# One core, a graph layer with residual and layer norm: another order of the work on every engine, half-size z columns, other group, ring and slot counts

### Which function is being tuned?

```python
N, D, K, R = 100000, 256, 4, 16          # 125000 edges: 100000 loops, 25000 others, sorted by dst
ZU = einsum('nd,kdr->knr', x, U)
zs, zd = ZU[:, src, :], ZU[:, dst, :]
logits = (zs * zd).sum(-1) / sqrt(R)
alpha = softmax of logits over the edges of one dst, for each k
agg = segment_sum(alpha[..., None] * zs, dst)
ssa = einsum('k,knr,kdr->nd', softmax(head_w), agg, U)
Z_half = 0.5 * x + 0.5 * ssa
residual = Z_half - (Z_half @ Dmat.T) @ Dmat
out = layernorm(x + relu(Z_half + 0.5 * (residual @ Dmat) - 0.05))
```

### What was edited?

The program order is built anew. In a round, each of the four transpose groups of a chunk (E 0 to 3) now stands at another place between the dense steps, and one ScalarE normalisation of a row tile follows each of eight places. A chunk's z product (E 4), its elementwise product (E 5) and its logits (E 6) come one round after its transposes. The softmax phases of a group are spread over thirteen places. Groups have 5 chunks instead of 7, the ring has 10 entries instead of 11, the lag is 8 rounds instead of 9, and there are 59 rounds instead of 58.

Columns of z are laid out in halves: partitions 0 to 63 hold the first 256 slots of a chunk and 64 to 127 the second 256, with src and dst side by side, where before src had partitions 0 to 63 and dst 64 to 127, all 512 slots wide. With that the copy of dst's z to both halves (L594, with the matrix dup) is gone; the scan becomes two scans of 64x256 with a carry between them and an addition; the product with G2 has 64 rows per matmul instead of 128, and closes both of a chunk's accumulations in a phase of its own. The tables are loaded by six transfers per chunk instead of three.

Transposes of both parts share three PSUM banks, and y has three instead of two. The dense part has five slots for x instead of four, and as the ring's entries fall free at the end, pairs of them serve as up to five more. The last block stores only its new rows, and its normalisation is shared by ScalarE and VectorE. At the start, the transfers of dst come ahead of the others.

```diff
-XSLOTS = 4
+XSLOTS = 5
...
-GC = 7
-GROUPS = CHUNKS // GC
+GC = 5
+GROUPS = -(-CHUNKS // GC)
 GT = GC * CT
 GS = GT * P
 KT = K * GT
-assert GROUPS * GC == CHUNKS and KT <= P
-RING = 11
-LAG = 9
+LAST_GT = (CHUNKS - (GROUPS - 1) * GC) * CT
+assert KT <= P
+RING = 10
+LAG = 8
 XSB = 3
 TURN = GT + 1
+EXTRA = RING // 2
...
+    def load():
+        j = done["loaded"]
+        if j < NBLOCKS and free_at and free_at[0][0] <= done["step"]:
+            slot = free_at.popleft()[1]
+            before, number = held.get(slot, (None, 0))
+            places[j] = (slot, number, before)
+            held[slot] = (j, number + 1)
+            order.append(("L", j))
+            done["loaded"] = j + 1
...
+    def d(n=1, tiles_each=2):
+        for _ in range(n):
+            s = done["step"]
+            b, m = divmod(s, STEPS)
+            if s >= NSTEPS:
+                return
+            load()
+            if m == 3 and b:
+                order.append(("W", b - 1))
+                tiles.extend((b - 1, t) for t in range(BT))
+            order.append(("D", b, m))
+            done["step"] += 1
+            if m == 2 and b:
+                order.append(("V", b - 1))
+            normalise(tiles_each)
+            raise_count()
...
+    mid = []
+    for i in range(CHUNKS + LAG + 2):
+        p, z = i - LAG, i - 1
         if i % GC == 0 and i // GC < GROUPS:
             order.append(("N", i // GC))
-        if 0 <= p + 1 < CHUNKS:
+        if i >= 2 and ((i - 2) % GC == GC - 1 and i - 2 < CHUNKS or i - 2 == CHUNKS - 1):
+            g = (i - 2) // GC
+            mid = [[("M", g, 1), ("M", g, 2)], [], [("M", g, 3), ("M", g, 4)], [], [("M", g, 5), ("M", g, 6)],
+                   [("M", g, 7)], [("M", g, 8)], [], [("M", g, 9), ("M", g, 10)], [], [("M", g, 11), ("M", g, 12)], [],
+                   [("M", g, 13), ("T", g * GC)]]
...
+        def after():
+            normalise(1)
+            if mid:
+                order.extend(mid.pop(0))
+
+        def dense():
+            d(1, 0)
+
+        last = p - 1
+        q(0)
+        dense(); after(); q(11, last)
+        q(1); e(0); after(); q(12, last)
+        q(2); q(3); e(4, z); q(4)
+        dense(); after(); q(13, last); e(5, z)
+        e(1); after(); q(5)
+        dense(); after(); q(6)
+        if (i + 1) % GC == 0 and (i + 1) // GC <= GROUPS:
+            order.append(("M", (i + 1) // GC - 1, 0))
+        e(2); after()
+        if 0 <= p + 1 < CHUNKS and (p + 1) % GC:
             order.append(("T", p + 1))
-        m()
-        e(0); m(); d(); q(0); m(); e(1); m(); e(2); m(); d(); q(1); m(); e(3); m(); e(4); m(2)
-        q(2); d(); m(); e(5); m(); q(3); d(); m(); e(6); m(); q(4); m(9); q(5)
-    while True:
-        n = len(order)
+        dense(); after(); q(7); q(8); q(9)
+        e(6, z)
+        e(3); after(); q(10)
+        if CHUNKS - RING < p < CHUNKS and (p % 2 == 1 or p == CHUNKS - 1):
+            ring = (p % RING) // 2
+            free_at.append((done["step"], XSLOTS + ring))
+            held[XSLOTS + ring] = (("chunk", p), 0)
+    while done["step"] < NSTEPS:
         d()
-        if len(order) == n:
-            return order
-
-
-ORDER = schedule()
+    normalise(2 * BT)
+    order.append(("D", NBLOCKS, 0))
+    order.append(("V", NBLOCKS - 1))
+    order.append(("W", NBLOCKS - 1))
+    tiles.extend((NBLOCKS - 1, t) for t in range(BT))
+    for _ in range(BT // 2):
+        normalise(1)
+        normalise(1, "dve")
+    for k in range(done["raised"], NBLOCKS):
+        order.append(("G", k))
+    return order, places
...
-        XT_BANK, Y_BANK, ET_BANK, Z_BANK, M_BANK = (0, 1), (2, 3), (4, 5), 6, 7
+        T_BANK, Y_BANK, Z_BANK, M_BANK = (0, 1, 5), (2, 3, 4), 6, 7
...
+        def x_rows(slot):
+            if slot < XSLOTS:
+                return xs[slot][:, :, :]
+            r = 2 * (slot - XSLOTS)
+            return xdT[:, r:r + 2, :, :].rearrange("p r h n -> p (r h n)").rearrange("p (t d) -> p t d", t=BT)
...
             def load_x(b):
-                s = b % XSLOTS
-                if b >= XSLOTS:
-                    sp.wait_ge(out_done[s], 16 * (b // XSLOTS))
-                    sp.sem_inc(dense_done, 1)
-                sp.dma_start(xs[s][:, :, :], block_rows(x, b)).then_inc(x_in[s], 16)
+                s, _, held = PLACES[b]
+                if isinstance(held, tuple):
+                    sp.wait_ge(y_ps, Y["P", held[1], 1] + 1)
+                elif held is not None:
+                    sp.wait_ge(out_done[s], 16 * (PLACES[held][1] + 1))
+                sp.dma_start(x_rows(s), block_rows(x, b)).then_inc(x_in[s], 16)
 
             def store_x(b):
+                s = PLACES[b][0]
                 sp.wait_ge(normed, BT * (b + 1))
-                if b > NBLOCKS - XSLOTS:
-                    sp.wait_ge(out_done[(b - 1) % XSLOTS], 16 * ((b - 1) // XSLOTS + 1))
-                    sp.sem_inc(dense_done, 1)
-                sp.dma_start(block_rows(out, b), xs[b % XSLOTS][:, :, :]).then_inc(out_done[b % XSLOTS], 16)
+                skip = (b * BN - block_base(b)) // BT
+                sp.dma_start(block_rows(out, b)[skip:P, :, :], x_rows(s)[skip:P, :, :]).then_inc(out_done[s], 16)
+
+            def raise_count(b):
+                s, number, _ = PLACES[b]
+                sp.wait_ge(out_done[s], 16 * (number + 1))
+                sp.sem_inc(dense_done, 1)
 
             def load_tables(i):
                 par = i % 2
-                sp.wait_ge(tab_out, 48 * (i // GC + 1))
+                sp.wait_ge(tab_out, TAB_OUT[i // GC])
                 free(sp, agg_done, i - 1)
-                cols = slice(i * CHUNK, (i + 1) * CHUNK)
-                for a, rows in ((1, BC[par][0:F, :]), (2, BC[par][F:2 * F, :]), (0, Ac[par][0:F, :])):
-                    sp.dma_start(rows, tab[a, :, cols].unsqueeze(1).to_broadcast([K, R, CHUNK])).then_inc(tab_in[par], 16)
+                for a, rows in ((1, BC[par][:, 0, :]), (0, Ac[par][:, :]), (2, BC[par][:, 1, :])):
+                    for w in range(2):
+                        cols = slice(i * CHUNK + w * HC, i * CHUNK + (w + 1) * HC)
+                        sp.dma_start(rows[w * F:(w + 1) * F, :], tab[a, :, cols].unsqueeze(1).to_broadcast([K, R, HC])
+                                     ).then_inc(tab_in[par], 16)
...
                     free(pe, lg_sb, i)
                     for s in range(2):
                         for h in range(HALVES):
-                            mm = pe.matmul(ps[Z_BANK][s * F:(s + 1) * F, :], U_sb[:, h, :],
-                                           xdT[:, r, h, :] if s else xsT[:, h, :], start=h == 0, stop=h == HALVES - 1)
+                            for w in range(2):
+                                cols = slice(w * HC, (w + 1) * HC)
+                                mm = pe.matmul(ps[Z_BANK][w * F:(w + 1) * F, s * HC:(s + 1) * HC], U_sb[:, h, :],
+                                               xdT[:, r, h, cols] if s else xsT[i % 2][:, h, cols],
+                                               start=h == 0, stop=h == HALVES - 1)
                     mm.then_inc(z_ps, 1)
-                elif ph == 5:
-                    pe.wait_ge(z_sb, i + 1)
-                    pe.matmul(ps[Z_BANK][:, :], dup[F:2 * F, :], Zst[F:2 * F, r, :], start=True, stop=True).then_inc(zd_ps, 1)
-                else:
+                elif ph == 6:
                     pe.wait_ge(prod_done, i + 1)
-                    for u in range(CT):
-                        mm = pe.matmul(ps[Z_BANK][:, u * 2 * K:(u + 1) * 2 * K], prod[i % 2][:, u * P:(u + 1) * P], blk[:, :],
-                                       start=True, stop=True)
+                    for a in range(2):
+                        for c in range(2):
+                            mm = pe.matmul(ps[Z_BANK][:, a * K * CT + c:(a + 1) * K * CT:2], prod[:, a, c * P:(c + 1) * P],
+                                           blk[:, :], start=True, stop=True)
                     mm.then_inc(lg_ps, 1)
 
             def edge_gradient(i, w):
                 y = Y["P", i, w]
-                if w == 0:
-                    pe.wait_ge(agg_done, i + 1)
-                free(pe, h_done, y - 1)
+                free(pe, h_done, y - NY + 1)
                 for u in range(2):
                     cols = slice((2 * w + u) * P, (2 * w + u + 1) * P)
-                    o = ps[Y_BANK[y % 2]][:, u * D:(u + 1) * D]
                     for h in range(HALVES):
-                        pe.matmul(o, xdT[:, i % RING, h, cols], Mh[:, h, :], start=h == 0, stop=False)
-                    mm = pe.matmul(o, agg[i % 2][:, cols], G2[:, :], start=False, stop=True)
-                mm.then_inc(y_ps, 1)
+                        pe.matmul(ps[Y_BANK[y % NY]][:, u * D:(u + 1) * D], xdT[:, i % RING, h, cols], Mh[:, h, :],
+                                  start=u + h == 0, stop=False)
+
+            def sums_gradient(i):
+                pe.wait_ge(agg_done, i + 1)
+                for u in range(2):
+                    for w in range(2):
```

(225 more changed lines are left out.)

139 lines of the change are left out of this document (70 added, 69 removed).

### What does the profiler show before the change?

One profiled execution on the slowest core, in us unless ns is written; L12 is line 12 of the kernel. 1 busy time (PEld: TensorE's weight loads), 2 busy tenths in 40 slices (PEclk: granted clock), 3 DMA queues, 4 the chain that ended last, 5 costly groups with the idle time before them and its releaser, 6 DMA issues.

```text
span 1680.3 us, 23905 instructions
## 1 busy us (share of the span) xinstructions
PE 1479.9 (88%) x7712; PEld 1182.5 (70%) x7712; DVE 990.7 (59%) x3157; ACT 900.3 (54%) x1856; POOL 629.3 (37%) x669
## 2 busy tenths in 40 slices
PE   5599989989998999899979989998889989998994
PEld 4486767766776677677767766776777777877883
DVE  6564455556555655655565555555777666665773
ACT  1066564545555555455555545554555666665774
POOL 6356431331333333233323332323344434446322
PEclk7799999989999999999999999998999999999997
DMA  4076645663565565466646554556677788888774
GB/s 132 1 259 218 215 157 169 194 193 134 191 194 171 187 190 195 140 198 195 194 140 201 190 187 162 188 176 199 206 253 235 271 285 296 317 320 299 291 277 157
DMA packets 83145, 343.41 MB, mean 204 GB/s; under 512 B 15970, under 2 KB 19769, under 8 KB 57933
## 3 DMA queue, kind: packets, MB, share of 16 engines
q1 hardware_dynamic: 49324, 247.87, 43.6%
q0 software_dynamic: 33696, 94.01, 17.0%
HBM read 195.17 MB, written 149.68 MB: 205 GB/s over the span
## 4 chain that ended last, share of the span: by engine, by line
PE 65%; ACT 12%; DMA 9%; DVE 8%; issue 5%; POOL 0%; SPq 0%; ACTq 0%; POOLq 0%
PE bank L566 27%; PE bank L611 10%; PE bank L556 8%; PE bank L589 6%; PE bank L612 5%; DMA out<-xs 4%; ACT XD L754 4%; DMA xs<-in_x 4%; PE bank L582 3%; ACT xs L709 3%; PE bank L594 3%; DVE stats L906 3%; ACT xdT L719 2%; ACT xsT L719 1%; ACT xT L695 1%
## 5 line engine op out<-in xcount | busy, mean ns | idle before, releaser
L566 PE MATMUL bank<-Md,xT 128*128 128x256 f32 x3136 | 763.7, 388 | 23.0 <-ACT xT L695 15.2
L566 PEld LDWEIGHTS bank<-Md,xT 128*128 128x128 f32 x3136 | 579.6, 195 | 94.0 <-ACT xT L695 22.1
L901 DVE SCALAR_TENSOR_TENSOR xs<-bank,xs 128x512 f32<-128x512 f32 x392 | 270.8, 691 | 399.9 <-PE bank L566 399.2
L695 ACT ACTIVATE xT<-bank 128x512 f32<-128x512 f32 x392 | 230.0, 589 | 335.3 <-PE bank L556 335.2
L709 ACT ACTIVATE xs<-xs,nmr,rstd 128x256 f32<-128x256 f32 x784 | 404.9, 593 | 1.3 <-DVE nmr L923 1.3
L479 POOL DMA_INDIRECT XD<-in_x,dst_idx x196 | 187.3, 956 | 561.0 <-DMA outc<-XD 512.8
L906 DVE BATCH_NORM_STATS2 stats<-xs 128x6 f32<-128x256 f32 x784 | 282.1, 402 | 0.0
L556 PE MATMUL bank<-ident,xs 128*128 128x128 f32 x1568 | 245.8, 281 | 25.2 <-DMA xs<-in_x 21.6
L556 PEld LDWEIGHTS bank<-ident,xs 128*128 128x128 f32 x1568 | 191.1, 144 | 98.7 <-issue 44.7
L472 POOL DMA_INDIRECT XS<-in_x,src_idx x196 | 185.9, 949 | 135.4 <-issue 57.6
L611 PE MATMUL bank<-Mh,xdT 128*128 128x256 f32 x784 | 206.3, 386 | 0.4 <-DVE agg L1013 0.4
(11 more groups left out here) (169 smaller groups left out, 1152.7 us busy)
## 6 DMA issues: line engine op xcount, KB each, us to landing
xs<-in_x SPq DMA_DIRECT2D x98, 1024.0 KB, 9.2
out<-xs SPq DMA_DIRECT2D x98, 1024.0 KB, 4.1
outc<-XD SPq DMA_DIRECT2D x38, 512.0 KB, 2.9
XS<-outc POOLq DMA_DIRECT2D x38, 512.0 KB, 5.6
BC<-tab SPq DMA_DIRECT2D x98, 128.0 KB
Ac<-tab SPq DMA_DIRECT2D x49, 128.0 KB
XS<-in_x,src_idx POOLq DMA_INDIRECT x196, 3.7
XD<-in_x,dst_idx POOLq DMA_INDIRECT x196, 5.6
```

Of the source, the lines that this page charges most:

```text
L566: mm = pe.matmul(ps[Y_BANK[y % 2]][:, u * D:(u + 1) * D], xT[n % XT][:, u, h, :], Md[:, h, :], start=h == 0, stop=h == HALVES - 1)
L695: act.activation(xT[n % XT][:, :, :, :].rearrange("p u h n -> p (u h n)"), ps[XT_BANK[n % 2]][:, :], ACT.Copy).then_inc(xt_sb, 1)
L901: dve.scalar_tensor_tensor(pair, ps[Y_BANK[y % 2]][:, :], ETA * LAM, pair, ALU.max, ALU.add).then_inc(h_done, 1)
```

### How long did it take before?

| | us |
|---|---|
| median of three runs | 1681.17 |
| the profiled execution's own time | 1682.13 |
| its span | 1680.3 |
| TensorE (PE) busy | 1479.9 (88%) |
| VectorE busy | 990.7 (59%) |
| ScalarE busy | 900.3 (54%) |
| GpSimd busy | 629.3 (37%) |
| granted TensorE clock, mean | 0.966 |
| HBM read and written | 195.17 MB, 149.68 MB |

### What did the forecast say?

TensorE was taken to bound the rounds; 85 to 97 us less work at most, 50 to 70 us fewer waits and 10 us at start and end summed to about 145 us less, 1536 us; predicted 1540 us, between 1470 and 1625.

### Did it help?

Change in run time: +8.1%.

The changed kernel takes 1818.99 us (median of four runs, 1812.93 to 1825.05) against 1680.7 us before (four runs): a ratio of 1.081, 95% interval 1.077 to 1.084. It is slower by some 138 us.

What follows compares the result with a forecast made beforehand.

Steps and rivals of the forecast that it cites:

- The prediction's sum: Whole kernel: less work, fewer waits and quicker start and end together take about 145 us off, giving 1536 us.
- VectorE's longer aggregation: VectorE in the rounds: the aggregation grows by some 1 us a chunk, for which VectorE has room.
- late tables: Rival in the rounds: tables come late, VectorE stands, 3 us more waiting in 49 rounds, near 1731 us; slower: chance 0.09.
- y banks: TensorE in the rounds, part of the late-tables rival: with VectorE standing in program order, TensorE runs out of these banks.
- The work taken away: TensorE in the rounds: 1.7 to 2.0 us less work for each of 49 chunks, 85 to 97 us at most.
- The copy of dst's z: TensorE, each chunk: two instructions of 512 columns go, saving 1.12 us a chunk.
- two G2 products of 64 rows run side by side: TensorE, each chunk: perhaps half of the G2 product's 1.7 us goes, saving 0.85 us.
- waits on ScalarE's copies of the edge transposes: TensorE in the rounds: most of these waits, 36.6 and 29.5 us, go; with f's, 50 to 70 us expected.
- the 18.4 us on f: TensorE in the rounds: the spread softmax should remove most of this wait, within the 50 to 70 us expected from waits.

### Why was the prediction wrong?

**The cause.** A chunk's tables are the softmax's results, loaded from HBM; VectorE needs them for the chunk's sums, and TensorE the sums for the product with G2. The change moved the request for them from a whole round ahead to just ahead of a round's last dense step (for the first chunk of each group, behind the group's softmax), and 48 of 49 chunks then stopped VectorE and, behind it, TensorE: TensorE waited 282.6 us for the sums, 0.4 us before, and after the stop at 809.6 us worked 6.2 us at the lower clock. With only the request of 39 chunks moved back to the start of the round, the changed kernel took 1577.84 us instead of 1818.99, faster than the 1680.7 us before, and the wait for the sums fell to 67.8 us, nearly all at the groups' first chunks. With only the request moved late in the kernel before, that took 2130.53 us (one run).

**The step that failed.** The prediction's sum charged nothing for the tables. It took VectorE's longer aggregation as about 1 us a chunk, for which it has room. The length was near (3.2 us from 811.39 to 814.6 in the changed kernel, 2.0 us from 801.33 to 803.3 in the kernel before), and the room is there: VectorE was busy for 59% of the span. But room on the average says nothing of when the operands arrive. In the changed kernel's round at 801 us, TensorE had 8.2 us of work from the first table request at 801.37 to its stop at 809.6, and request to sums took 13.3 us: 3.8 us until the sixth transfer was issued, 6.2 us until it landed, 3.2 us of aggregation. In the kernel before, 21.8 us lay between a chunk's request and its first use. A price could have been had from the trace before: some 0.6 us for each table load's issue, and 2.9 to 9.2 us to landing for other transfers, of 512 KB and 1 MB, in the page's table of DMA issues; the tables' own landing isn't in it.

**The rival that came true.** The prediction named late tables as the strongest way to a slower kernel, with 3 us a round and 1731 us, and gave all slower outcomes a chance of 9%. TensorE's wait alone was 5.9 us a stop (282.6 over 48), and with the clock a stop cost about 7.7 us: with the request moved to the start of the round, 38 stops fewer brought the last dense store forward by 294 us. The prediction doesn't say how it came to 3 us. It also had TensorE run out of y banks, the PSUM banks of the products; TensorE stood on the sums themselves, and its only listed wait for VectorE's work on a y bank is 3.9 us.

**The clock.** After the stop from 809.6 to 814.7 us the granted clock is 0.50 for 6.2 us, so about 3.1 us of work at full pace are lost on top of 5.1 us of waiting. Over the run it is less: with the request moved back, 38 stops fewer took 85 us off TensorE's busy time, 2.2 us a stop. As an estimate from the means and the two levels, 0.893 over 1811.1 us is some 387 us at 0.50, and 0.966 over 1680.3 us in the kernel before some 114. With half of the table transfers left out, TensorE's wait fell by 133 us and the profiled span by 185, as the mean granted clock rose from 0.893 to 0.945. The Trainium skill, "TensorE: Matmul & The Clock Gate", section "HAM oscillation — how this bites in real kernels", describes a loop whose wait for a DMA in each pass sends the array back to the lower clock each time; the trace agrees, with 0.50 after 1.00 at the stop at 809.6 us.

**What was right.** The work taken away is real. The copy of dst's z is gone, and two G2 products of 64 rows run side by side: with the table request at the start of the round, eight instructions took 1.07 us start to start (805.53 to 806.60) where they had taken about 1.7, so some 0.65 us a chunk and not 0.85. The 66 us of waits on ScalarE's copies of the edge transposes, and the 18.4 us on f, a value of the softmax, are no longer listed. With the tables asked for early for the groups' first chunks too, and for that the softmax's phases closer together, the kernel took 1536.95 us, close to the 1536 that the prediction's sum came to. This is in part luck: in that run TensorE was done by 1470 us of a span of 1528.4, GpSimd's stores came last, and TensorE again waited for the softmax (45.8 us); the sum has neither.

**What the sum left out besides.** GpSimd's indirect stores at the end took 520 us in the kernel before and 522 in the changed one, of which 70 and 67 us were waits for dense rows to be stored. With the request at the start of the round they took 512 us with 4.7 us of such waits, and TensorE was done 84 us before the end.

### What carries over to other kernels?

When a schedule is rewritten, write down for every transfer how much time lies between its request and its first use, and set it against issue plus landing as the trace has them, with whatever stands ahead of the request in the issuing engine's program (here a store that waited for ScalarE); busy shares don't show it. The Trainium skill, "DMA: Bandwidth & Descriptors", section "Rules for kernel authors", advises both to issue a transfer early and wait for it late, and not to split one in two by partition halves; the runs agree with the first (an earlier request made 38 of 48 waits go), and of the second they show only that three transfers instead of six, with half the bytes, shortened each stop from 5.9 to 3.1 us.

### What was not expected of the hardware?

The six table transfers are 64 KB each, and issuing them took over half as long as the last one's landing: in the changed kernel's round at 801 us 0.53 us as a rule and 1.31 us for one, 3.8 us from the first issue to the sixth, and 6.2 us from there to landing. A store of 1 MB had been issued just ahead of them; no run here parts its share in that from the transfers' own.

A stop costs more than it lasts. With the request moved early TensorE's wait fell by 215 us (282.6 to 67.8) and the last dense store came 294 us earlier; with half of the transfers left out the wait fell by 133 us and the profiled span by 185. In the round at 801 us the granted clock was 0.50 for 6.2 us after a stop of 5.1 us.
